# Routed expert slots: the order of TensorE's products inside a slot, and the lag of the transposes and of the results

### What is the reference?

```python
logits = xt @ gate_w.T
_, idx = jax.lax.top_k(logits + beta, K)
probs = jax.nn.sigmoid(jnp.take_along_axis(logits, idx, axis=-1))
c = jnp.zeros((B, E), xt.dtype).at[jnp.arange(B)[:, None], idx].add(probs)
g = jnp.einsum('bh,ehm->bem', xt, gate_proj_w)
u = jnp.einsum('bh,ehm->bem', xt, up_proj_w)
h = jax.nn.silu(g) * u
eo = jnp.einsum('bem,emh->beh', h, down_proj_w)
combined = jnp.einsum('beh,be->bh', eo, c)
...
return (combined + shared_out).reshape(B0, S0, H0)
```

### What does the change do?

Per slot the same instructions are issued, in another order. On TensorE the old order is: big product 1, big 2, big 3, row transpose of r + 2, hidden transposes of r - 1, down product of r - 2 (two halves). The new order is: big 1, first half of the down product of r - 3, big 2, second half, hidden transposes of r - 2, big 3, row transpose of r + 2. ScalarE copies the transposed hidden rows of r - 2 at the head of its slot, ahead of silu, where it copied those of r - 1 at the end. VectorE makes the scaled result of r - 3 at the head of its slot, where it made that of r - 2 at the end. One slot more drains at the end of the stage.

```diff
--- before.py
+++ after.py
@@ -663,22 +663,22 @@
 
             def routed(j, v):
                 r = j * UNROLL + v
+                if not isinstance(r, int) or 2 <= r < SLOTS + 2:
+                    w = v % 2
+                    act.wait_ge(hidT_tr, r - 1)
+                    after(act, y_mm, r - 3)
+                    nc.scalar.activation(hidT[w].rearrange("p a t -> p (a t)"), hidT_ps[w],
+                                         ACT.Copy).then_inc(hidT_done, 1)
                 if not isinstance(r, int) or r < SLOTS:
                     act.wait_ge(slot_mm, r + 1)
                     after(act, slot_hid, r - 1)
                     nc.scalar.activation(sgate[v % 2], gu_ps[v % 2][:, 0:M], ACT.Silu).then_inc(slot_silu, 1)
                 if not isinstance(r, int) or r + 2 < SLOTS:
                     row_high(*unit_at(j, v + 2))
-                if not isinstance(r, int) or 1 <= r <= SLOTS:
-                    w = (v - 1) % 2
-                    act.wait_ge(hidT_tr, r)
-                    after(act, y_mm, r - 2)
-                    nc.scalar.activation(hidT[w].rearrange("p a t -> p (a t)"), hidT_ps[w],
-                                         ACT.Copy).then_inc(hidT_done, 1)
 
             row_high(0, 0)
             row_high(0, 1)
-            slots(routed, 1, act)
+            slots(routed, 2, act)
 
             for v in range(UNROLL):
                 act.wait_ge(res_out[v], 16 * SLOTS // UNROLL)
@@ -902,6 +902,12 @@
 
             def routed(j, v):
                 r = j * UNROLL + v
+                if not isinstance(r, int) or r >= 3:
+
+                    w = (v - 3) % UNROLL
+                    dve.wait_ge(y_mm, r - 2)
+                    nc.vector.tensor_scalar(eo[w][:], y_ps[w % 2], rowt[w][:, P + 1:P + 2], None,
+                                            ALU.mult).then_inc(eo_done, 1)
                 if not isinstance(r, int) or r < SLOTS:
                     dve.wait_ge(slot_silu, r + 1)
                     after(dve, hidT_tr, r - 1)
@@ -909,16 +915,10 @@
                                             ALU.mult).then_inc(slot_hid, 1)
                 if not isinstance(r, int) or r + 2 < SLOTS:
                     row_low(*unit_at(j, v + 2))
-                if not isinstance(r, int) or r >= 2:
-
-                    w = (v - 2) % UNROLL
-                    dve.wait_ge(y_mm, r - 1)
-                    nc.vector.tensor_scalar(eo[w][:], y_ps[w % 2], rowt[w][:, P + 1:P + 2], None,
-                                            ALU.mult).then_inc(eo_done, 1)
 
             row_low(0, 0)
             row_low(0, 1)
-            slots(routed, 2, dve)
+            slots(routed, 3, dve)
 
 
             for n in range(UNITS + 3):
@@ -1116,48 +1116,59 @@
                 nc.tensor.transpose(rowT_ps[v % 2][:, 0:P], rowt[v][:, 0:P], ident[:]).then_inc(rowT_tr, 1)
 
 
-            own = [pe.alloc_register(f"expert{k}") for k in range(UNROLL + 2)]
+            own = [pe.alloc_register(f"expert{k}") for k in range(UNROLL + 3)]
             coming = [pe.alloc_register(f"next_expert{k}") for k in range(UNROLL)]
 
             def expert(v):
-                return bass.ds(pe.snap(own[v + 2], min_val=0, max_val=E - 1), 1)
+                return bass.ds(pe.snap(own[v + 3], min_val=0, max_val=E - 1), 1)
 
             def block_turns(j):
-                for k in range(2):
+                for k in range(3):
                     pe.reg_mov(own[k], own[UNROLL + k])
                 for k in range(UNROLL):
-                    pe.reg_mov(own[k + 2], coming[k])
+                    pe.reg_mov(own[k + 3], coming[k])
+
+            def result(j, v, a):
+
+                r = j * UNROLL + v
+                if not isinstance(r, int) or r >= 3:
+                    if a == 0:
+                        after(pe, eo_done, r - 4)
+                        pe.wait_ge(hidT_done, r - 2)
+                    last = mm(y_ps[(v - 3) % 2], hidT[(v - 3) % 2][:, a, :], down[:, expert(v - 3), a, :], start=a == 0,
+                              stop=a == MC - 1, skip_group_check=True)
+                    if a == MC - 1:
+                        last.then_inc(y_mm, 1)
 
             def routed(j, v):
                 r = j * UNROLL + v
                 u = v % 2
-                if not isinstance(r, int) or r < SLOTS:
+                more = not isinstance(r, int) or r < SLOTS
+                if more:
                     e = expert(v)
                     hi, lo = rh[v % 4][:], rl[v % 4][:]
                     pe.wait_ge(rl_done, r + 1)
                     after(pe, slot_hid, r - 1)
-                    mm(gu_ps[u][:, :], hi, gu_hi[:, e, :], start=True, stop=False)
-                    mm(gu_ps[u][:, :], hi, gu_lo[:, e, :], start=False, stop=False)
-                    mm(gu_ps[u][:, :], lo, gu_hi[:, e, :], start=False, stop=True).then_inc(slot_mm, 1)
+                    mm(gu_ps[u][:, :], hi, gu_hi[:, e, :], start=True, stop=False, skip_group_check=True)
+                result(j, v, 0)
+                if more:
+                    mm(gu_ps[u][:, :], hi, gu_lo[:, e, :], start=False, stop=False, skip_group_check=True)
+                result(j, v, 1)
+                if not isinstance(r, int) or 2 <= r < SLOTS + 2:
+                    w = v % 2
+                    pe.wait_ge(slot_hid, r - 1)
+                    after(pe, hidT_done, r - 3)
+                    for a in range(MC):
+                        last = nc.tensor.transpose(hidT_ps[w][:, a * P:(a + 1) * P], hid[w][:, a * P:(a + 1) * P],
+                                                   ident[:])
+                    last.then_inc(hidT_tr, 1)
+                if more:
+                    mm(gu_ps[u][:, :], lo, gu_hi[:, e, :], start=False, stop=True,
+                       skip_group_check=True).then_inc(slot_mm, 1)
                 if not isinstance(r, int) or r + 2 < SLOTS:
                     row_T(*unit_at(j, v + 2))
                 if v == 4 and (not isinstance(j, int) or j + 1 < SLOTS // UNROLL):
                     pe.reg_load(coming, exp_i[0:1, bass.ds((j + 1) * UNROLL, UNROLL)])
-                if not isinstance(r, int) or 1 <= r <= SLOTS:
-                    w = (v - 1) % 2
-                    pe.wait_ge(slot_hid, r)
-                    after(pe, hidT_done, r - 2)
-                    for a in range(MC):
-                        last = nc.tensor.transpose(hidT_ps[w][:, a * P:(a + 1) * P], hid[w][:, a * P:(a + 1) * P],
-                                                   ident[:])
-                    last.then_inc(hidT_tr, 1)
-                if not isinstance(r, int) or r >= 2:
-                    e = expert(v - 2)
-                    after(pe, eo_done, r - 3)
-                    pe.wait_ge(hidT_done, r - 1)
-                    for a in range(MC):
-                        last = mm(y_ps[u], hidT[u][:, a, :], down[:, e, a, :], start=a == 0, stop=a == MC - 1)
-                    last.then_inc(y_mm, 1)
 
             def block_of(j, n):
                 block_turns(j)
@@ -1175,6 +1186,7 @@
             block_of(SLOTS // UNROLL - 1, UNROLL)
             routed(SLOTS // UNROLL - 1, UNROLL)
             routed(SLOTS // UNROLL - 1, UNROLL + 1)
+            routed(SLOTS // UNROLL - 1, UNROLL + 2)
 
             pe.wait_ge(slot_hid, SLOTS)
             pe.wait_ge(hidT_done, SLOTS)
```

### Where does the old version spend its time?

How to read it: one execution, slowest core, us unless ns; L and a number is a source line. 1 busy time by engine, 2 the same in 40 slices (tenths; PEclk the granted TensorE clock), 3 DMA queues, 4 the chain that set the end, 5 groups by cost and what they waited for, 6 DMA issues and landing times.

```text
span 283.1 us, 5932 instructions
## 1 busy us (share of the span) xinstructions
PE 240.4 (85%) x1313; PEld 177.3 (63%) x1314; DVE 161.8 (57%) x704; ACT 135.0 (48%) x502; POOL 176.0 (62%) x221
## 2 busy tenths in 40 slices
PE   8979768878987679794799999999999999987840
PEld 3858654536546255554588878788888888853330
DVE  4776885474857592951256555655555566520770
ACT  2955855244563553531255545555554555511640
POOL 7936378767787878773046666666566566660770
PEclk9986985959999988799599999999999999999995
DMA  6893011101011111231413323333333333107950
GB/s 159 247 341 85 0 48 42 48 29 57 29 60 40 38 48 49 75 108 40 104 30 93 90 72 98 83 78 85 84 77 85 77 85 88 37 21 262 394 216 19
DMA packets 28486, 26.34 MB, mean 93 GB/s; under 512 B 7062, under 2 KB 22435, under 8 KB 28464
## 3 DMA queue, kind: packets, MB, share of 16 engines
q1 hardware_dynamic: 22592, 15.45, 19.9%
q0 software_dynamic: 4352, 8.53, 9.4%
q10 hardware_dynamic: 1520, 2.10, 2.0%
HBM read 14.84 MB, written 11.75 MB: 94 GB/s over the span
## 4 chain that ended last, share of the span: by engine, by line
PE 59%; POOL 16%; issue 7%; ACT 6%; DMA 5%; DVE 3%; SPq 0%; POOLq 0%; ACTq 0%; DVEq 0%
POOL expert_rows L480 13%; PE bank L1159 11%; PE bank L1139 7%; PE bank L1140 6%; PE bank L1141 6%; PE bank L1151 6%; PE bank L1061 4%; PE bank L1001 3%; PE bank L1116 3%; DMA xnT<-expert_results 2%; PE bank L947 2%; POOL rstd L472 2%; PE bank L963 2%; PE bank L1184 2%; PE bank L997 2%
## 5 line engine op out<-in xcount | busy, mean ns | idle before, releaser
L499 POOL DMA_INDIRECT expert_results<-eo,rowt x72 | 70.4, 978 | 53.1 <-issue 30.3
L480 POOL DMA_INDIRECT expert_rows<-src,slot x64 | 63.8, 997 | 21.6 <-issue 17.9
L908 DVE TENSOR_TENSOR work<-work,bank 128x256 f32<-128x256 f32 x72 | 30.3, 421 | 49.0 <-ACT work L669 49.0
L669 ACT ACTIVATE work<-bank 128x256 f32<-128x256 f32 x72 | 27.7, 384 | 52.6 <-PE bank L1141 52.6
L1159 PE MATMUL bank<-down,work 128*128 x288 | 44.6, 277 | 0.1
L1061 PE MATMUL bank<-xT,gu_f 128*128 128x512 f32 x64 | 35.7, 709 | 5.6 <-DVE X L826 5.6
L1159 PEld LDWEIGHTS bank<-down,work 128*128 128x128 f32 x288 | 37.8, 191 | 1.1 <-issue 0.6
L1139 PE MATMUL bank<-gu_hi,rh 128*128 x72 | 35.4, 492 | 1.9 <-DVE rl L900 1.3
L1140 PE MATMUL bank<-gu_lo,rh 128*128 x72 | 29.3, 407 | 0.0
L1141 PE MATMUL bank<-gu_hi,rl 128*128 x72 | 29.1, 404 | 0.0
L676 ACT ACTIVATE work<-bank 128x256 f32<-128x256 f32 x72 | 28.1, 390 | 1.3 <-PE bank L1151 0.7
(11 more groups left out here) (161 smaller groups left out, 446.6 us busy)
## 6 DMA issues: line engine op xcount, KB each, us to landing
rowt<-expert_rows SPq DMA_DIRECT2D x72, 66.0 KB, 1.9
X<-n_L_attn_in_sequence_bwc SPq DMA_DIRECT2D x8, 256.0 KB, 4.0
X<-expert_results SPq DMA_DIRECT2D x8, 256.0 KB, 6.7
xnT<-expert_results ACTq DMA_DIRECT2D x8, 256.0 KB, 7.7
out<-X SPq DMA_DIRECT2D x7, 256.0 KB, 2.6
expert_results<-eo,rowt POOLq DMA_INDIRECT x72, 2.3
gu_f<-in_L_ffn_gate_proj_w SPq DMA_DIRECT2D x1, 1024.0 KB, 6.6
gu_f<-in_L_ffn_up_proj_w SPq DMA_DIRECT2D x1, 1024.0 KB, 9.8
```

The lines of the kernel that those rows point to most:

```text
L480: nc.gpsimd.indirect_dma_start(rows_d, bass.IndirectOffsetOnAxis(ap=slot[i % SRC][:, n // TOPK, n % TOPK:n % TOPK + 1], axis=0), src[i % S ...
L499: nc.gpsimd.indirect_dma_start(res_d, bass.IndirectOffsetOnAxis(ap=rowt[v][:, P:P + 1].bitcast(U32), axis=0), eo[v][:], None, bounds_check ...
L669: nc.scalar.activation(sgate[v % 2], gu_ps[v % 2][:, 0:M], ACT.Silu).then_inc(slot_silu, 1)
L908: nc.vector.tensor_tensor(hid[v % 2], sgate[v % 2], gu_ps[v % 2][:, M:2 * M], ALU.mult).then_inc(slot_hid, 1)
```

### How fast was the old version?

| | before |
|---|---|
| median of 3 runs | 285.06 us |
| the profiled execution | 284.92 us, span 283.1 us |
| TensorE matmul busy | 240.4 us (85%) |
| TensorE weight load busy | 177.3 us (63%) |
| VectorE busy | 161.8 us (57%) |
| ScalarE busy | 135.0 us (48%) |
| GpSimd busy | 176.0 us (62%) |
| share of TensorE in the chain that ended last | 59% |
| TensorE busy, 180 to 200 us | 19.69 of 20.00 us |
| VectorE, ScalarE busy, 180 to 200 us | 11.43 and 10.79 of 20.00 us |
| granted clock, 160 to 240 us | 1.00 |

### What happened to the run time?

Slower: a run takes 9.1% more time than it did.

The changed kernel takes 311.6 us (median of 10 runs, 309.6 to 313.15), the kernel before 285.54 us on the same chip (10 runs, 284.28 to 286.79): the ratio is 1.091, 95% interval 1.087 to 1.095. The forecast was slower, 291.3 us with a range to 294.5 us: the direction held, but the loss is 26 us, four times the 6 us that the forecast named. The profiled execution of the changed kernel took 308.94 us, less than any of its 10 timed runs, so its trace shows 24.1 us of these 26 us (span 307.2 us against 283.1 us).

The account below looks back on a forecast made before the run. TensorE was taken to bound the routed stage at about 1.48 us per slot. Waits of 0.07 to 0.10 us per slot, 5 to 7 us over 72 slots, plus about 0.3 us of drain gave 291.3 us, range 285.5 to 294.5 us.

Parts of the forecast that it names:

- TensorE bounds the stage and the change removes no work: Routed stage: TensorE never leaves the chain, about 1.48 us per steady slot, 72 times; the change takes no product away.
- 0.6 us of waits for the hidden rows: TensorE in the whole routed stage before the change: its waits for others are small, so little idle time to win.
- The latency that became exposed: Transposes to ScalarE's copy to down product: only big 3, a row transpose and big 1 lie between, 0.58 us.
- The step that failed: TensorE's wait for the copy before the down product: 0.07 to 0.10 us per slot, 5 to 7 us over 72 slots.
- the forecast's sum: Transposes' end to first down pass's end: 0.04 start, 0.38 copy, 0.04 handover, about 0.30 restart: 0.76, nearer 0.79 us with weight load.
- 0.04 us from the copy's end to the down product's weight load: Handover from ScalarE's copy back to TensorE, put at another 0.04 us.
- The restart of the row of products: TensorE's down product after a wait: about 0.30 us from start to first pass's end, slightly more with the weight load.
- the longer drain: End of the routed stage, where one slot more drains: adds about 0.3 us.
- The other side that the forecast named: TensorE's big products shed overhead between small ones, 0.05 us per slot or more, and quicker copy: 281 us; chance of faster 0.13.

### Why the direction was right and the size wrong

The main cause of the loss is that TensorE waits in every steady slot for ScalarE's copy of the transposed hidden rows, because the new order leaves too little work between the transposes and the down product that uses them. With the down product fed from a constant and not waiting for the copy, every engine's order being the changed one, the kernel took 285.76 us and a slot 1.47 us, as before the change (ratio 0.999, 0.995 to 1.003), against 311.6 us and 1.83 us with the wait. With the transposes moved up to stand right behind the first big product and the whole down product behind the second, all waits kept and nothing left out, it took 285.25 us.

- That TensorE bounds the stage and the change removes no work was right. Before, a steady slot took 1.48 us, the sum of its products, and after it takes 1.83 us for the same ones. The forecast read 0.6 us of waits for the hidden rows; the same view has another 0.3 us of them, at the transposes. Small as they were, these waits of the kernel before could not show a wait that the new order makes.
- The latency that became exposed, transposes to copy to down product, was named rightly. Between the transposes and the down product the new order has big 3, a row transpose and big 1, about 0.58 us. When one more big product, 0.235 us, was put between, the slot fell from 1.83 to 1.60 us.
- The step that failed is the size of that latency. The forecast took 0.07 to 0.10 us per slot, 5 to 7 us in all; measured are 0.36 us per steady slot and 23.1 us over the 71 intervals of the stage, as the few long slots grew by less. By the forecast's sum the first pass of the down product ends 0.79 us after the transposes end, 0.10 us later than the 0.69 us at which it would end without waiting; by the trace it ends after 1.05 us. The forecast set 0.04 us from the copy's end to the down product's weight load, with the time of one handover between other engines. In the changed kernel it is 0.25 us (201.79 to 202.04 us), the largest error among the terms.
- Of these 0.25 us, 0.13 us are the work on the weights' address, which depends on the slot's expert and is done from a register. In the trace the wait for the copy is an instruction of TensorE's sequencer; the address work, 0.06 us with gaps of about 0.05 us on either side, stands behind it and ahead of the weight load. With a fixed expert, so without that address work, the weight load followed the copy by 0.12 us, the slot fell from 1.83 to 1.70 us and the kernel to 298.58 us. Before the change the address work was there too and cost nothing: the copy ended at 203.64 us, the address work was over at 204.06 us, and the weight load came at 204.31 us, in its place in the row of products. The Trainium skill, "Perfetto Trace Analysis", section "Sequencer Loop", says that a sequencer reads one instruction after another, pushes instructions for the engine into a queue, in which they wait for their semaphores, and executes control instructions itself. The trace agrees: the address work, which does not depend on the copy, starts 0.11 us after the wait instruction and not during the wait.
- What remains of the miss is smaller. Even without address work the weight load starts 0.12 us after the copy's end and not 0.04 us, which adds 0.08 us: the sequencer's wait instruction does start 0.04 us after the copy's end, but takes 0.05 us, and the weight load follows 0.02 to 0.03 us after its end. The restart of the row of products adds 0.05 us: the forecast reckoned 0.33 us from the start of the weight load to the end of the first pass; measured are 0.38 us (two passes from 202.04 to 202.53 us, less 0.11 us for the second). 0.10 + 0.13 + 0.08 + 0.05 us make the 0.36 us.
- The forecast gave the longer drain 0.3 us. From the last silu to the end of the span there are 36.2 us after against 34.9 us before, 1.3 us more. That is not the price of one more slot to drain: with the same number of slots to drain it was 34.5 us without the copy's wait and 34.7 us with the transposes moved up (one profiled execution each). With the wait and a fixed expert it was 34.8 us. So the 1.3 us go with the wait and the address work behind it too.
- The other side that the forecast named, big products that get quicker with small ones between them, did not show: with the wait out of the way the interleaved slot takes 1.47 us against 1.48 us, where that side needed a gain of 0.05 us or more.

A comparison of the variants shows how the loss grows. Without the copy's wait the weight load of the down product comes 0.56 us after the transposes' start. It came 0.49 us later than that in the changed kernel and 0.36 us later with a fixed expert, and the slots grew by 0.36 and 0.23 us over 1.47 us. With one more big product between, the free-running place is an estimated 0.56 + 0.235 = 0.80 us, the load came at 1.06 us, 0.26 us late, and the slot grew by 0.13 us. In all three about 0.13 us of the delay is absorbed and the rest is lost in every slot. The traces show where: without a wait the weight load starts 0.50 us before the first pass ends (211.38 to 211.88 us), since the big product ahead is still running, and after a wait 0.38 us before.

### What carries over to other kernels?

When the order on the bounding engine is changed, measure for every result that leaves the engine and comes back how much work lies between, and compare it with the full round trip: end of the producer, handover, the other engine's instruction, handover, the wait instruction, and any address work that sits behind the wait. What the work between falls short of the round trip is paid in every slot (0.36 us here, 0.13 us with one more big product between), and adding lag by one slot does not help if the producer moves later by as much. Look for such a loss in the chain and in the idle time of the weight loads: the view of waits showed 2.2 us for a wait that cost 23 us. Whether working out the address ahead of the wait would save the 0.13 us was not run.

### What did the runs show of the hardware?

- A product whose address comes from a register, and whose wait is not met when it is reached, started its weight load 0.25 us after the releasing instruction's end; with a fixed address 0.12 us after. The wait was an instruction of the sequencer of 0.05 us, and the address work behind it one of 0.06 us. When the wait was met early, the same address work cost nothing: with the transposes moved up the slot took 1.48 us, as before the change.
- The order of big and small products on TensorE made no difference at a granted clock of 1.00: 1.48 us per slot with the three big ones in a row, 1.47 us with small ones between each pair. Big products of 512 columns advanced the chain by 0.23 to 0.24 us and passes of 128 columns by 0.11 us in the steady slots, wherever nothing was waited for.
- TensorE's busy sum rose from 240.4 to 255.4 us for the same 1313 recorded instructions and was 241.0 us in the same order without the wait, so part of the waiting was recorded as busy.
